# Audio tower layer: the retrieval products with features on partitions and 500 tokens moving, queries no longer stored

### What is the reference?

```python
# x (8, 3000, 256) float32; after the tokenizer h is (8, 1500, 256)
p = max over rows t, t+1                      # window 2, stride 1
h = blur of three taps with stride 2 over p   # per channel
# layer 0
n = layernorm(h)
keys, queries, values = n @ Wk, n @ Wq, n @ Wv
rate = sigmoid(n @ Wlr + blr) * 0.1
loss = sum(mean((lmm(Ws, bs, keys) - values) ** 2, -1) * rate)   # lmm: x = x + silu(x @ W[i] + b[i]), i = 0, 1
gWs, gbs = grad(loss)                         # over all 12000 tokens
nWs, nbs = adamw_step(Ws, gWs), adamw_step(bs, gbs)
h = h + lmm(nWs, nbs, queries)                # the retrieval
# 8 experts
n = layernorm(h)
w = softmax(mean(n, axis=0) @ Wr + br)        # mean over the batch of 8
y_e = relu(bn2(relu(bn1(n @ W1[e] + b1[e])) @ W2[e] + b2[e])) @ Wo[e] + bo[e]
out = h + sum_e w_e * y_e
```

### What was edited?

In the gradient sweep the query product, its copy and its store go away. Instead the transposed and split normed rows (`x_t`, three buffers instead of two) are stored to `x_dram`, two DMAs for a pair, in runs of 125 numbers. After the Adam step a product Wq by the new first memory matrix is formed (`w_a`), and the bias gradients are formed as columns (features on partitions). In the block sweep the tokens move: for each half of a group (4 tiles, 500 tokens) and each half of the output features there are three products of six matmuls, x by `w_a`, x by `w_q` and x1 by `w_1`. ScalarE applies Silu with the bias as a per-partition operand, VectorE adds. The result is transposed back to tokens on partitions (float32 transposes), added to h, normed, and transposed again in float32, and the split is made while the PSUM bank is read. A half's work is spread over the 16 steps by the table `TURNS`, in two places of a step. The hand-over copy covers one half of the group; the softmax uses Tanh in place of Sigmoid.

```diff
-    q_dram = nc.dram_tensor("q_dram", (B, TOKENS, D), F32, kind="Internal").ap()
+    x_dram = nc.dram_tensor("x_dram", (NJ, 128, 2, KT, B, TOK), F32, kind="Internal").ap()
...
+        w_q = sb_keep("w_q", [128, 2, KT, D], F32R)
+        w_a = sb_keep("w_a", [128, 2, KT, D], F32R)
+        w_1 = sb_keep("w_1", [128, 2, KT, D], F32R)
+        new_bias = sb_keep("new_bias", [128, 2, KT])
...
-                    if s.has(0):
-                        b, d, r = s.batch(0), s.at(0), s.slot(0, 2)
-                        one = slice(b, b + 1) if isinstance(b, int) else bass.ds(b, 1)
-                        sp.wait_ge(q_copied, s.n(0))
-                        sp.dma_start(q_tok[one].rearrange("a p n -> p (a n)")[:, 2 * d * D:2 * (d + 1) * D],
-                                     qbuf[:, r].rearrange("p v d -> p (v d)")).then_inc(q_stored[r], 16)
...
+                        b, d, r = s.batch(0), s.at(0), s.slot(0, 3)
+                        one = slice(b, b + 1) if isinstance(b, int) else bass.ds(b, 1)
+                        sp.wait_ge(xtl_ready, s.n(0))
+                        for v in range(2):
+                            sp.dma_start(x_dram[2 * d + v, :, :, :, one, :].rearrange("p h k a t -> p (h k) (a t)"),
+                                         x_t[:, r].rearrange("p h (k v) t -> p (h k) v t", v=2)[:, :, v, 0:TOK].bitcast(F32)
+                                         ).then_inc(x_stored[r], 16)
...
-                        act.wait_ge(q_filled, s.n(0))
-                        if s.has(2):
-                            act.wait_ge(q_stored[s.slot(0, 2)], s.b * (16 * DUOS // 2) + 16 * (s.t // 2))
-                        nc.scalar.copy(qbuf[:, s.slot(0, 2)], zd).then_inc(q_copied, 1)
...
-                        if s.has(1):
-                            pe.wait_ge(t1_ready, s.n(1))
-                        for v in range(2):
-                            last = product(zd[:, v, :], lambda h, k: xt[:, h, 2 * k + v, 0:TOK],
-                                           lambda h, k: w_q[:, h, k, :])
-                        last.then_inc(q_filled, 1)
...
+                    for m in range(KT):
+                        at = 2 * (l * KT + m)
+                        for v in range(2):
+                            last = mm(p_tr[:, at:at + 2], dz_sum[:, l, v, m * 128:(m + 1) * 128], ones[:, 0:2],
+                                      start=(v == 0), stop=(v == 1), skip_group_check=True)
...
+                pe.wait_ge(new_ready, 2)
+                for m in range(KT):
+                    for k in range(KT):
+                        last = mm(p_v[:, 512 + m * D:512 + (m + 1) * D], wq_t[:, k, m * 128:(m + 1) * 128],
+                                  raw_k[:, k, :], start=(k == 0), stop=(k == KT - 1), skip_group_check=True)
+                last.then_inc(product_filled, 1)
...
+                nc.scalar.copy(flat(w_a[:, HI]), p_v[:, 512:1024]).then_inc(newh_ready, 1)
...
+        TURNS = {"za": (0, 4), "q": (1, 6), "zb": (3, 8), "rt": (5, 10), "xt": (7, 12)}
+        ALONE = {"za": (0, 3), "q": (1, 4), "zb": (2, 6), "rt": (5, 8), "xt": (7, 9)}
+        FEAT, GATE = 13, 15
...
+        def turn(s, piece, later=0):
+            if not retrieves(s):
+                return None
+            steps = (ALONE if alone(s) else TURNS)[piece]
+            return steps.index(s.i - later) if s.i - later in steps else None
...
+        def bank(s, o, m):
+            return (p_1, p_2)[o][m] if alone(s) else p_r[m]
...
+                def drain(s, m):
+                    o = turn(s, "za")
+                    if o is not None:
+                        act.wait_ge(za_filled, s.half(o, m))
+                        if s.later(o, 1):
+                            act.wait_ge(r_ready, s.half(o, m) - 2)
+                        nc.scalar.activation(x1f[:, m, :], bank(s, o, m)[:, 0:NTOK], ACT.Silu,
+                                             bias=new_bias[:, 0, m:m + 1]).then_inc(sa_ready, 1)
+                    o = turn(s, "zb")
+                    if o is not None:
+                        act.wait_ge(zb_filled, s.half(o, m))
+                        if s.later(o, 1):
+                            act.wait_ge(rt_filled, s.half(o, 1) - 2)
+                        nc.scalar.activation(r_t[:, m, :], bank(s, o, m)[:, 0:NTOK], ACT.Silu,
+                                             bias=new_bias[:, 1, m:m + 1]).then_inc(sb_ready, 1)
+                    o = turn(s, "xt")
+                    if o is not None:
+                        act.wait_ge(xt_filled, s.half(o, m))
+                        if not alone(s):
+                            if o == 0:
+                                act.wait_ge(copied, s.J * 16)
+                            else:
+                                act.wait_ge(l1_filled, Pace(s.J, E - 1).n(0, 2))
+                        nc.scalar.copy(xt_target(o, m, HI), xt_source(bank(s, o, m))).then_inc(xth_ready, 1)
...
-                    b = s.tile(2)
-                    if b is not None:
-                        act.wait_ge(za_filled, s.m(b))
-                        if s.has_m(b - 1):
-                            act.wait_ge(sa_ready, s.m(b - 1))
-                        nc.scalar.activation(rsg[:, 0, :], bank_za(s)[0:TOK, 0:D],
-                                             ACT.Sigmoid).then_inc(sga_ready, 1)
-                    b = s.tile(1)
-                    if b is not None:
-                        act.wait_ge(qt_filled, s.m(b))
-                        if s.has_m(b - 1):
-                            act.wait_ge(za_filled, s.m(b - 1))
-                        nc.scalar.copy(q_t[:, :, :, :].rearrange("p h k t -> p (h k t)"),
-                                       bank_q(s)[:, 0:4 * TP]).then_inc(qt_ready, 1)
-                    b = s.tile(0)
-                    if b is not None:
-                        act.wait_ge(q_loaded[b % 4], s.J * 32 + 16 * (b // 4 + 1))
-                        if s.has_m(b - 1):
-                            act.wait_ge(qt_filled, s.m(b - 1))
-                        nc.scalar.copy(qs[:, HI, :], qin[:, b % 4, :]).then_inc(qh_ready, 1)
...
+                def x1_sum(s, o, m):
+                    dve.wait_ge(q_filled, s.half(o, m))
+                    dve.wait_ge(sa_ready, s.half(o, m))
+                    nc.vector.tensor_tensor(x1f[:, m, :], bank(s, o, m)[:, 0:NTOK], x1f[:, m, :],
+                                            ALU.add).then_inc(x1_ready, 1)
+                def x1_low(s, o, m):
+                    dve.wait_ge(x1h_ready, s.half(o, m))
+                    nc.vector.tensor_tensor(x1s[:, LO, m, :], x1f[:, m, :], x1s[:, HI, m, :],
+                                            ALU.subtract).then_inc(x1l_ready, 1)
+                def residue(s, o, m):
+                    dve.wait_ge(sb_ready, s.half(o, m))
+                    nc.vector.tensor_tensor(r_t[:, m, :], x1f[:, m, :], r_t[:, m, :], ALU.add).then_inc(r_ready, 1)
+                def to_tokens(s, o, half):
+                    b = GRP * group_of(o) + 2 * half
+                    dve.wait_ge(rt_filled, s.half(o, half))
+                    dve.wait_ge(h_loaded[o], s.J * 32 + 32)
+                    if not alone(s):
+                        dve.wait_ge(acc_ready, s.J * B - (0 if o == 0 else GRP))
+                    nc.vector.tensor_tensor(res[:, b:b + 2, :], h_in(s, o, half),
+                                            tiles(bank(s, o, half)), ALU.add).then_inc(res_ready, 1)
+                    dve.wait_ge(res_ready, s.half(o, half))
+                    for v in range(2):
+                        last = nc.vector.bn_stats(stats[:, half, v, :], res[:, b + v, :])
+                    last.then_inc(stat_ready, 1)
+                def moments(s, o, half):
+                    for v in range(2):
+                        last = nc.vector.bn_aggr(mv[:, half, v, :], stats[:, half, v, :])
+                    last.then_inc(mv_ready, 1)
+                def normed(s, o, half):
+                    b = GRP * group_of(o) + 2 * half
+                    dve.wait_ge(rstd_ready, s.half(o, half))
+                    if s.later(o, 1):
+                        dve.wait_ge(xt_filled, s.half(o, half) - 2)
+                        dve.wait_ge(feat_added, s.J * ADDS + (1 if o else 0))
+                    for v in range(2):
+                        last = nc.vector.tensor_scalar(xn2[:, 2 * half + v, :], res[:, b + v, :],
+                                                       mv[:, half, v, 0:1], rstd[:, half, v, :],
+                                                       ALU.subtract, ALU.mult)
+                    last.then_inc(xn_ready, 1)
+                def normed_low(s, o, half):
+                    dve.wait_ge(xth_ready, s.half(o, half))
+                    nc.vector.tensor_tensor(xt_target(o, half, LO), xt_source(bank(s, o, half)), xt_target(o, half, HI),
+                                            ALU.subtract).then_inc(xtl_ready, 1)
...
-                        dve.wait_ge(q1_ready, s.m(min(b + 2, B - 1)))
```

(127 more changed lines are left out.)

590 lines of the change are left out of this document (241 added, 349 removed).

### What does the profiler show before the change?

How to read it: one execution, slowest core, us unless ns; L and a number is a source line. 1 busy time by engine, 2 the same in 40 slices (tenths; PEclk the granted TensorE clock), 3 DMA queues, 4 the chain that set the end, 5 groups by cost and what they waited for, 6 DMA issues and landing times.

```text
span 2743.6 us, 47606 instructions
## 1 busy us (share of the span) xinstructions
PE 2643.9 (96%) x15942; PEld 2355.0 (86%) x15942; DVE 1886.9 (69%) x3593; ACT 1765.6 (64%) x3164; POOL 663.1 (24%) x746
## 2 busy tenths in 40 slices
PE   4999999999957999999999999999999999999998
PEld 3888888888856989989898989989898998989887
DVE  4888888888675756666575766667566666757554
ACT  2555555555455767677777777777677777777665
POOL 4665565566333110011011001101100110110100
PEclk9999999999967999999999999999999999999999
DMA  3222121221031100010111001011100101011000
GB/s 117 71 80 80 63 77 67 79 73 51 28 115 61 35 24 27 28 50 27 43 35 32 19 28 50 27 44 34 36 21 23 50 27 50 28 39 31 7 26 10
DMA packets 76999, 124.42 MB, mean 45 GB/s; under 512 B 3863, under 2 KB 60762, under 8 KB 74754
## 3 DMA queue, kind: packets, MB, share of 16 engines
q1 hardware_dynamic: 76754, 121.39, 13.5%
HBM read 59.93 MB, written 36.86 MB: 35 GB/s over the span
## 4 chain that ended last, share of the span: by engine, by line
PE 69%; POOL 1%; issue 1%; DVE 1%; ACT 0%; DMA 0%; SPq 0%; ACTq 0%; DVEq 0%; POOLq 0%
PE p L1471 59%; PE p_z L1471 5%; PE p_t L1479 4%; PE p_z L1529 1%; POOL ffn_w L1200 0%; PE p_z L1543 0%; PE p L1479 0%; DMA qin<-q_dram 0%; POOL rstd L1183 0%; POOL feat L1194 0%; POOL var_eps L1178 0%; DVE xn L1410 0%; ACT ffn_w L1302 0%; PE p_z L1539 0%; DVE rs L1422 0%
## 5 line engine op out<-in xcount | busy, mean ns | idle before, releaser
L1471 PE MATMUL p<-ffn_w,h2s 128*125 128x256 f32 x4608 | 600.0, 282 | 2.7 <-DVE h2s L1343 2.2
L1471 PEld LDWEIGHTS p<-ffn_w,h2s 128*125 128x125 f32 x4608 | 575.1, 186 | 22.2 <-issue 5.4
L1471 PE MATMUL p<-h1s,ffn_w 128*128 128x500 f32 x2304 | 560.9, 392 | 1.0 <-DVE h1s L1343 1.0
L1471 PE MATMUL p<-xt_use,ffn_w 128*128 128x500 f32 x2304 | 557.7, 391 | 0.0
L1343 DVE TENSOR_TENSOR h2s<-h2f,h2s 128x500 fp32r<-128x500 f32 x384 | 261.0, 681 | 421.7 <-ACT h2s L1220 421.7
L1471 PEld LDWEIGHTS p<-xt_use,ffn_w 128*128 128x128 f32 x2304 | 427.0, 189 | 79.8
L1471 PEld LDWEIGHTS p<-h1s,ffn_w 128*128 128x128 f32 x2304 | 420.8, 189 | 76.8 <-DVE h1s L1343 1.2
L1215 ACT ACTIVATE h2f<-p,bn_shift,bn_scale 128x500 f32<-128x500 f32 x384 | 295.3, 769 | 243.4 <-PE p L1471 243.4
L1343 DVE TENSOR_TENSOR h1s<-h1f,h1s 128x500 fp32r<-128x500 f32 x384 | 260.4, 678 | 175.9 <-ACT h1s L1220 174.5
L1336 DVE SCALAR_TENSOR_TENSOR acc<-p,gate,acc 125x256 f32<-125x256 f32 x768 | 327.7, 474 | 53.0 <-PE p L1471 25.3
L1215 ACT ACTIVATE h1f<-p,bn_shift,bn_scale 128x500 f32<-128x500 f32 x384 | 298.6, 778 | 10.4 <-PE p L1471 10.4
(11 more groups left out here) (209 smaller groups left out, 4054.7 us busy)
## 6 DMA issues: line engine op xcount, KB each, us to landing
xt_use<-xt_new SPq DMA_DIRECT2D x24, 1000.0 KB, 10.4
h_dram<-hbuf SPq DMA_DIRECT2D x48, 250.0 KB
q_dram<-qbuf SPq DMA_DIRECT2D x48, 250.0 KB
qin<-q_dram SPq DMA_DIRECT2D x96, 125.0 KB
res<-h_dram SPq DMA_DIRECT2D x96, 125.0 KB
out_dram<-acc SPq DMA_DIRECT2D x24, 500.0 KB
rows<-in_x_dram SPq DMA_DIRECT2D x8, 1250.0 KB
rows<-in_x_dram SPq DMA_DIRECT2D x8, 1000.0 KB
```

Source lines behind the costliest of these rows:

```text
L1471: last = mm(dst, left(h, k), right(g, k), start=start and n == 1, stop=stop and n == 3 * KT, skip_group_check=True)
```

### How fast was the old version?

| | before |
|---|---|
| median of 3 runs | 2747.32 us |
| profiled execution, own time | 2745.39 us |
| its span | 2743.6 us |
| PE busy | 2643.9 us (96%) |
| PE weight loads busy | 2355.0 us (86%) |
| DVE busy | 1886.9 us (69%) |
| ACT busy | 1765.6 us (64%) |
| POOL busy | 663.1 us (24%) |

### What was predicted before the run?

The prediction took TensorE to bound both sweeps. From 2747 us it subtracted 50 (gradient sweep) and 135 (block sweep) and added 13 for new waits and the extra weight product: 2575 us, range 2515 to 2635.

### Faster or slower?

New time over old: 0.9772, so faster.

| | before | after |
|---|---|---|
| median | 2747.8 us (4 runs, 2747.18 to 2748.43) | 2685.53 us (4 runs, 2684.71 to 2685.86) |
| ratio to before, 95% interval | 1 | 0.9772 [0.976, 0.9784] |
| span of the profiled execution | 2743.6 us | 2682.7 us |
| PE busy | 2643.9 us | 2533.8 us |
| DVE busy | 1886.9 us | 1738.8 us |

What follows compares the result with a forecast made beforehand.

Steps and rivals of the forecast that it cites:

- TensorE's stream bounds the block sweep: Block sweep: TensorE busy 1599.55 of 1600 us at full clock, so removing its work should shorten the run.
- The forecast's other side: Block sweep: TensorE waits 1.3 us in each of 192 steps, 250 us come back, about 2825 us; slower had chance 0.05.
- the 10 us that the forecast added for such waits: Block sweep: about 10 us of new waits where steps carry two pieces of retrieval at once.
- 135 us less work: Block sweep, whole run: 401 us of products, bias matmuls and transposes go, 266 us of products and float32 transposes come.
- 76.1 us of query products: Gradient sweep: the 576 query matmuls go, 76.1 us of pace.
- 50 us were forecast: Gradient sweep: 50 us gained, after about 25 us of the 76.1 us is taken back as new waits.
- busy 559.65 of 560 us, so what it no longer does should shorten the run: Gradient sweep: TensorE bounds it, so less work shortens the run until another engine or chain of waits takes over.
- the 25 us for the chain over the engines: Gradient sweep: pairs hang together by a chain over three engines, so about 25 us returns as new waits.
- The new part behind Adam: After the Adam step: the extra weight product, hidden by nothing, costs a few us more.

### Why was the forecast right in direction and wrong in size?

The kernel got 62 us faster, where 172 were forecast, and 55.5 of them come from the block sweep, in which TensorE has that much less to issue. The gradient sweep gave 5.0 us.

**Right: TensorE's stream bounds the block sweep, and less of it shortens the run.** Before, it was busy 1599.55 of 1600 us there; after, 1598.01. With every retrieval transpose done twice the kernel took 136 us more. The stretch from the first to the last expert matmul got 55.5 us shorter. The forecast's other side, 2825 us because long operations on 500 tokens would make TensorE wait ahead of the expert layers, did not come: no wait stands before the new products. Nor did the 10 us that the forecast added for such waits.

**Wrong, the first main cause (about 70 us of the 110 that were missed): the matmuls of the block sweep were mis-priced.** The forecast held 135 us less work there, 125 after waits, and 55.5 us came. It took a group's busy time divided by its count and called it the pace. The busy time of a short group holds the tail of its last matmul, which runs while the next group has already begun. A bias matmul stands alone, so all of its duration counted, 0.285 us. The right price is the distance from start to start. The kernel before:

```profile
1023.79 0.87 PE L1471 MATMUL p_z<-new_w,q_t 128*125 128x256 f32 x6
1024.50 0.28 PE L1529 MATMUL p_z<-new_bias,bias_on 128*125 128x256 f32 x1
1024.62 0.56 PE L1479 MATMUL p_t<-eye_r,qs 125*128 125x126 f32 x4
1025.02 1.62 PE L1471 MATMUL p<-ffn_w,h2s 128*125 128x256 f32 x12
```

The kernel after:

```profile
1063.07 0.59 PE L1572 MATMUL p_r<-eye,xn 125*128 125x125 f32 x4
1063.42 1.66 PE L1498 MATMUL p<-ffn_w,h2s 128*125 128x256 f32 x12
...
1072.20 1.54 PE L1498 MATMUL p_r<-x1s,w 128*128 128x500 f32 x6
1073.58 1.58 PE L1498 MATMUL p<-ffn_w,h2s 128*125 128x256 f32 x12
```

| matmul | count | priced | start to start | us priced | us by start |
|---|---|---|---|---|---|
| retrieval product, 256 columns | -1152 | 0.149 | 0.71/6 = 0.118 | -172 | -136 |
| bias | -192 | 0.285 | 0.12 | -55 | -23 |
| transpose through fp32r | -1200 | 0.145 | 0.40/4 = 0.10 | -174 | -120 |
| retrieval product, 500 columns | +864 | 0.242 | 1.38/6 = 0.23 | +209 | +199 |
| float32 transpose | +384 | 0.148 | 0.35/4 = 0.0875 | +57 | +34 |
| sum | | | | -135 | -46 |

The measured 55.5 us lie near the 46, not the 135. The 9 us between close when the distances are added up over both traces instead of being multiplied by counts of the whole run. Between the first and the last matmul of expert layer 1 the retrieval products with 256 columns take 125.4 us, the bias matmuls 21.0 and the transposes 111.1 before; after, the products with 500 columns take 177.9 and the float32 transposes 31.0. That is 48.6 us less, the small matmuls of router and gate take 1.6 us less, and the expert matmuls, which did not change, 4.8 us less (1602.8 and 1598.0): 55.0 us in all. The shorter a group, the more it was over-priced, and the change removes short groups and brings long ones, so the errors did not cancel. The price of a bias matmul was measured by itself: with each of them issued four times the profiled execution took 93.3 us more, where 0.285 us each would have been 164 us, and the bias matmuls beside the expert products stood 0.119 us apart; the rest of the 93.3 us is mostly a standstill of another kind (see the last section).

The Trainium skill, page "TensorE: Matmul & The Clock Gate", section "Back-to-back issue gap", gives the distance of isolated matmuls at the full clock as columns/2.4 + 2.5 ns. By it 256 columns are 109 ns and 500 are 211 ns; the trace has 118 and 230, somewhat more, and both far from the durations on record (about 285 and 390 ns). For a stream of weight loads and matmuls the same section gives about 131 ns at 512 columns; the trace, with a weight load for each matmul, does not show that. The Trainium skill, page "Perfetto Trace Analysis", section "Summary: the profiler window per engine type", says that the end of a TensorE instruction in the profile is an estimate. No run here shows the true end; the rows above show that the recorded duration is no price, since a bias matmul of 0.28 us is followed by the next after 0.12.

**Wrong, the second main cause (45 us): the gradient sweep was taken to be bound by TensorE's stream alone.** 76.1 us of query products were removed, 25 us were held back for waits, 50 us were forecast, and 5.0 came. The step that failed is "busy 559.65 of 560 us, so what it no longer does should shorten the run", and with it the 25 us for the chain over the engines, which took 71 by the same prices. Even by the distance of 0.118 us the removed matmuls were 68 us of issue. In a period of 14.57 us TensorE's own stream took 14.50 us, and beside it, at about 14.45 us, lay a loop through four engines: key product on TensorE, tanh on ScalarE, x and statistics on VectorE, rstd on GpSimd, shift on VectorE, xn and the copy of x1 on ScalarE, transposes on TensorE, next key product. The query product lay beside it. Shown by three runs: with 480 of the 576 query matmuls left out of the kernel before, and nothing else changed, its time was the same (ratio 1.0001 [0.9992, 1.0011]), its gradient sweep 4.3 us shorter and its block sweep 7 us longer; with the x1 copy taken off that loop (and the row maximum moved, which alone changed nothing) the kernel after took 2664.43 instead of 2685.53 us, its period falling from 14.45 to 14.01 us; with the same two moves the kernel before gained only 4 us, because TensorE's own stream takes 14.50 us there. How the kernel before came to 14.57 us, above both limits, was not traced in full; part of it is waiting that its busy time hides behind the tails of matmuls. What sets the 14.01 us is open too. The new stores of `x_t`, in runs of 500 bytes, cost nothing that shows: with nearly all query matmuls left out and none of these stores the period was 14.47 us, and it is 14.45 us with them.

The new part behind Adam, held at 3 us, cost nothing on balance: from the last gradient matmul to the first expert matmul both kernels take 95.4 us.

### What carries over to other kernels?

Price a matmul that is to be removed by the distance to the next start in the timeline, not by the busy time of its group divided by its count; in groups of one to twelve the latter was 5 to 140% too high here. A busy share of 100% does not say how far away the next limit is, and can hide short waits: follow one period from an operation to the same operation of the next period, and see whether what goes away is a member of that row. Where two limits lie within 1% of each other, removing one alone is worth that 1%; here the removed product was worth 5 us, and 23 us once a 0.55 us copy (with the row maximum) was moved as well.

### What did the runs show of the hardware that was not expected?

- With the 192 bias matmuls left out of the block sweep, or 576 added, TensorE stood still for up to 2.7 and 3.0 us in the first group of matmuls behind each of the nine returns to the head of the loop, with no releaser on record (22.2 and 23.1 us of idle time; 24.3 and 24.8 us from start to start). Shortly behind four and five of these the granted clock was 0.50 for 3.4 us (once 6.8 us), 1.2 GHz in place of 2.4. In the first case this turned a saving of some 21 us into a loss: 11 us in the profiled execution, 13 by the medians. With 480 matmuls left out of the gradient sweep, and the block sweep's code as it was, a small form of it came (intervals up to 0.91 us). With the transposes done twice it did not come. The cause is open. A run that adds or drops instructions in a loop has to be searched for it before its time is read.
- A float32 transpose of 125 columns takes 0.0875 us from start to start, one through fp32r with 126 columns 0.10 us.
- VectorE's row maximum took 2.28 us where it was, and 1.53 us when moved behind the low half of `x_t`; the sum `dz_sum` that now follows it went from 1.18 to 1.76 us. Most of the time did not vanish, it moved to the operation that then stood beside the same long GpSimd operation (2.14 us, line 454). That this operation is the cause was not tested.
